# Graph network layers on one core: one gathered tile in five steps of sixteen, in place of four, loaded row by row by SyncE and ACT

### Which function is being tuned?

```python
src, dst = edge_index                       # 212,500 edges, 12,500 nodes
h = node_features @ enc_W + enc_b           # 64 features a node
for l in range(3):
    cat = jnp.concatenate([h[src], h[dst], edge_features], axis=-1)
    m = jax.nn.relu(cat @ msg_W1[l] + msg_b1[l]) @ msg_W2[l] + msg_b2[l]
    agg = jax.ops.segment_sum(m, dst, num_segments=n_nodes)
    h = _gru_cell(agg, h, gru_Wih[l], gru_Whh[l], gru_bih[l], gru_bhh[l])
y = jax.nn.relu(h @ ro_W1 + ro_b1) @ ro_W2 + ro_b2
return _layernorm(x + y, axis=-1)
```

### What was edited?

A layer's single tiles are those of steps 3, 6, 9, 12 and 15 of each sixteen (64 a layer, without the last step). SyncE and ACT still load 64 rows each of such a tile, but both in pieces of 16 rows, of which each has a place in the order of steps by `5 * m - 25 + 4 * q`; SyncE goes through those due for a group of steps before the group's inputs, ACT through those due in a step after that step's share of the GRU.

```diff
--- before.py
+++ after.py
@@ -63,10 +63,10 @@
 SINGLE_TILE = EDGE_TILES - 1
 SP_ROWS = 64
 PIECES = 4
-AHEAD_OF = 5
 PIECE = (128 - SP_ROWS) // PIECES
 SINGLE_SEMS = 4
-SINGLES = GROUPS - 1
+SINGLE_STEPS = [m for m in range(STEPS - 1) if m % 16 in (3, 6, 9, 12, 15)]
+SINGLES = len(SINGLE_STEPS)
 PAIRS = CHUNKS // 2
 X_PIECES = [(0, 1), (1, 4), (4, 9), (9, 14)]
 ENC_PAIRS = PAIRS + 1
@@ -175,8 +175,8 @@
         pre_all = sb("pre", [128, 2, EDGE_TILES, HID])
         pre = [pre_all[:, s] for s in range(2)]
         both = pre_all[:].rearrange("p s g f -> p (s g f)")
-        raw_nodes = zr[0:GROUPS, 0:128].bitcast(I32)
-        offsets = p_src[ROW_SLOTS].rearrange("p t f -> p (t f)")[0:GROUPS, 0:128].bitcast(I32)
+        raw_nodes = zr[0:SINGLES, 0:128].bitcast(I32)
+        offsets = p_src[ROW_SLOTS].rearrange("p t f -> p (t f)")[0:SINGLES, 0:128].bitcast(I32)
         first_i = both[0:STEPS // 2, 0:2 * BLOCKS * 128].bitcast(I32)
         first_rel = both[0:STEPS // 2, 2 * BLOCKS * 128:4 * BLOCKS * 128]
         msg = [sb(f"msg{s}", [128, EDGE_TILES, HID + 1]) for s in range(2)]
@@ -424,7 +424,7 @@
 
         def has_singles(m):
 
-            return m % GROUP == GROUP - 1 and m // GROUP < SINGLES
+            return m in SINGLE_STEPS
 
         def single_rows(eng, kind, l, m, first, n, landed):
 
@@ -433,7 +433,7 @@
             if k >= ROW_SLOTS:
                 eng.wait_ge(joined, k - ROW_SLOTS + 1)
             for at in range(first, first + n, PIECE):
-                here = offsets[m // GROUP:m // GROUP + 1, at:at + PIECE]
+                here = offsets[nth_single(0, m):nth_single(0, m) + 1, at:at + PIECE]
                 starts = nc.values_load_multi_w_load_instructions(
                     here, engines=(kind,), min_val=0, max_val=(NODES - 1) * ROW_BYTES,
                     skip_runtime_bounds_check_because="src holds nodes, and a row of the table is as long as the factor")[1]
@@ -441,16 +441,13 @@
                     eng.dma_start(p_src[k % ROW_SLOTS][p:p + 1, SINGLE_TILE, :].bitcast(U8),
                                   table[bass.ds(start, ROW_BYTES)].unsqueeze(0)).then_inc(landed[nth_single(l, m) % SINGLE_SEMS], 16)
 
-        def pieces_at(m):
-
-            due = [(m + AHEAD_OF - q, q) for q in range(PIECES)]
-            if m == 0:
-                due = [(GROUP - 1, q) for q in range(PIECES) if GROUP - 1 + q <= AHEAD_OF]
-            return [(at, q) for at, q in due if at < STEPS and has_singles(at)]
+        def pieces_between(a, b):
+
+            return [(m, q) for m in SINGLE_STEPS for q in range(PIECES) if a <= max(5 * m - 25 + 4 * q, 0) < b]
 
         def nth_single(l, m):
 
-            return l * SINGLES + m // GROUP
+            return l * SINGLES + SINGLE_STEPS.index(m)
 
         def chunk_stages(m):
 
@@ -638,7 +635,8 @@
                     if l == 0:
                         sp.wait_ge(offsets_made, 1)
                     for g in range(2, GROUPS):
-                        single_rows(sp, mybir.EngineType.SP, l, GROUP * (g - 2) + GROUP - 1, 0, SP_ROWS, sp_singles)
+                        for m, q in pieces_between(0 if g == 2 else 5 * (GROUP * (g - 1) - 6), 5 * (GROUP * g - 6)):
+                            single_rows(sp, mybir.EngineType.SP, l, m, PIECE * q, PIECE, sp_singles)
                         group_inputs(n0 + g, g)
                         group_windows(l, n0 + g, g)
                         if l == LAYERS - 1 and g % 2:
@@ -646,7 +644,8 @@
                         if l == 0 and g % 2:
                             shift_counts(g // 2 - 1)
                             chunk_nodes(g // 2 + 1)
-                    single_rows(sp, mybir.EngineType.SP, l, STEPS - 1 - GROUP, 0, SP_ROWS, sp_singles)
+                    for m, q in pieces_between(5 * (GROUP * (GROUPS - 1) - 6), 5 * STEPS):
+                        single_rows(sp, mybir.EngineType.SP, l, m, PIECE * q, PIECE, sp_singles)
                     if l == 0:
                         shift_counts(LOOPED - 1)
                         shift_counts(LOOPED)
@@ -1132,7 +1131,7 @@
                             windows_ahead(l, GROUPS * l + g, g)
                         for c, j in chunk_stages(m):
                             fast_chunk(l, c, j)
-                        for at, q in pieces_at(m):
+                        for at, q in pieces_between(5 * m, 5 * m + 5):
                             single_rows(act, mybir.EngineType.Activation, l, at, SP_ROWS + q * PIECE, PIECE, act_singles)
                     for c, j in END_STAGES[l == LAYERS - 1]:
                         fast_chunk(l, c, j)
@@ -1585,7 +1584,7 @@
         "x_pad": x,
         "x_halves": np.concatenate([pad(x, 2 * ENC_PAIRS * CHUNK)[:ENC_PAIRS * CHUNK].T, pad(x, 2 * ENC_PAIRS * CHUNK)[ENC_PAIRS * CHUNK:].T], 0),
         "src": src.transpose(2, 0, 1, 3).reshape(128, STEPS, EDGE_TILES),
-        "src_single": src[GROUP - 1::GROUP, BLOCKS - 1, :, RUN - 1],
+        "src_single": src[SINGLE_STEPS, BLOCKS - 1, :, RUN - 1],
         "dst": dst[place].transpose(2, 0, 1, 3).reshape(128, STEPS, EDGE_TILES),
         "dst_steps": dst.reshape(STEPS // 2, 2, STEP),
         "dst_first": dst[place][..., 0].reshape(STEPS // 2, 2 * BLOCKS * 128),
```

### Where does the old version spend its time?

How to read it: one execution, slowest core, us unless ns; L and a number is a source line. 1 busy time by engine, 2 the same in 40 slices (tenths; PEclk the granted TensorE clock), 3 DMA queues, 4 the chain that set the end, 5 groups by cost and what they waited for, 6 DMA issues and landing times.

```text
span 9804.2 us, 71434 instructions
## 1 busy us (share of the span) xinstructions
PE 2784.2 (28%) x6986; PEld 1521.9 (16%) x6986; DVE 3510.7 (36%) x4596; ACT 345.3 (4%) x542; POOL 4621.0 (47%) x4865
## 2 busy tenths in 40 slices
PE   2323232222332312222222222232223222222223
PEld 1111111111111111111111111111111111111111
DVE  2333333333333423333333333332333333333334
ACT  0000000000000000000000000000000000000001
POOL 5444444444444344444444444435544444444453
PEclk6555555555555555555555555555555555555555
DMA  3111111111111111111111111111111111111111
GB/s 83 31 31 31 31 30 31 31 29 29 31 31 31 29 29 31 28 30 30 30 30 30 30 30 30 30 29 29 31 30 30 31 30 30 31 30 31 30 31 24
DMA packets 350333, 307.50 MB, mean 31 GB/s; under 512 B 148483, under 2 KB 236553, under 8 KB 349463
## 3 DMA queue, kind: packets, MB, share of 16 engines
q0 software_dynamic: 155328, 159.81, 8.6%
q1 hardware_dynamic: 117167, 109.08, 3.9%
q10 hardware_dynamic: 77328, 33.96, 1.4%
HBM read 279.43 MB, written 22.83 MB: 31 GB/s over the span
## 4 chain that ended last, share of the span: by engine, by line
SPq 58%; issue 38%; DVE 2%; PE 1%; DMA 1%; ACT 0%; DVEq 0%; ACTq 0%
SPq L441 47%; SPq L437 7%; SPq L603 2%; SPq L594 1%; SPq L495 1%; DVE work_ps L1413 1%; SPq L591 1%; DVE folds L1429 0%; DVE p_src L1410 0%; DMA q_tab<-p_src 0%; DMA p_src<-p_tab 0%; SPq L610 0%; SPq L623 0%; DVE sums L1439 0%; PE bank L929 0%
## 5 line engine op out<-in xcount | busy, mean ns | idle before, releaser
L734 POOL DMA_INDIRECT p_src<-p_tab,idx_all x4830 | 4595.1, 951 | 5102.5 <-DVE work_ps L1413 3431.8
L885 PE MATMUL bank<-hot,folds 128*128 128x96 f32 x2496 | 643.4, 405 | 4125.8 <-issue 2409.0
L1410 DVE TENSOR_TENSOR p_src<-work_ps,p_src 128x512 f32<-128x512 f32 x624 | 427.1, 684 | 3535.6 <-DMA p_src<-p_tab 3090.1
L885 PEld LDWEIGHTS bank<-hot,folds 128*128 128x128 f32 x2496 | 517.3, 288 | 4388.5 <-issue 2565.4
L872 PE MATMUL work_ps<-w_edges,msg 128*128 128x512 f32 x1248 | 1094.3, 975 | 66.3 <-issue 34.5
L1424 DVE SCALAR_TENSOR_TENSOR work_ps<-work_ps,rel 128x1024 f32<-128x1024 f32 x624 | 768.8, 1232 | 21.5
L1413 DVE TENSOR_TENSOR work_ps<-p_src,bank 128x1024 f32<-128x1024 f32 x624 | 766.9, 1229 | 21.4
L1429 DVE TENSOR_REDUCE folds<-work_ps 128x256 f32<-128x1024 f32 x624 | 758.0, 1215 | 0.1
L882 PE MATMUL bank<-hot,counts 128*34 128x96 bf16 x416 | 68.4, 259 | 2234.8 <-issue 1153.7
L1439 DVE TENSOR_TENSOR sums<-bank,sums 128x96 f32 x624 | 158.3, 254 | 765.4 <-remote 572.8
L882 PEld LDWEIGHTS bank<-hot,counts 128*34 128x34 bf16 x416 | 27.0, 108 | 2355.7 <-issue 1232.0
(11 more groups left out here) (157 smaller groups left out, 1595.1 us busy)
## 6 DMA issues: line engine op xcount, KB each, us to landing
p_src<-p_tab ACTq DMA_DIRECT2D x9792, 0.2 KB
p_src<-p_tab SPq DMA_DIRECT2D x9792, 0.2 KB
p_src<-p_tab,idx_all POOLq DMA_INDIRECT x4830
msg<-in_edge_k SPq DMA_DIRECT2D x156, 256.0 KB
pick<-rel_tab SPq DMA_DIRECT2D x312, 96.0 KB
windows_sb<-q_tab ACTq DMA_DIRECT2D x312, 24.0 KB
windows_sb<-q_tab SPq DMA_DIRECT2D x312, 24.0 KB
pick<-q_tab ACTq DMA_DIRECT2D x312, 24.0 KB
```

The source lines that it names most:

```text
L734: pool.indirect_dma_start(out=p_src[r][0:rows, t, :], out_offset=None, in_=p_tab[l][0:NODES, :], in_offset=bass.IndirectOffsetOnAxis(ap=id ...
L885: last = nc.tensor.matmul(fold_ps, folds[:, b, :], hot_all[n % 2][:, s * BLOCKS + b, 1:WINDOW + 1], start=(b == 0), stop=(b == BLOCKS - 1))
L1410: nc.vector.tensor_tensor(rows, edge_ps[k % 2], rows, ALU.add).then_inc(with_edge, 1)
```

### How long did it take before?

| | before |
|---|---|
| time, median of 3 runs | 9813.08 us (9783.5 to 9827.24) |
| profiled execution, its own time | 9806.11 us |
| span of the profile | 9804.2 us |
| busy: PE, DVE, ACT, POOL | 28%, 36%, 4%, 47% |
| mean granted TensorE clock | 0.571 of full speed |
| row loads of SyncE and of ACT | 9,792 each |
| indirect gathers of GpSimd | 4,830 |

### Did it help?

New time over old: 1.0905, so slower.

The changed kernel takes 10,695.92 us (median of 8 runs, 10,683.54 to 10,713.56) against 9,810.83 us before (8 runs): ratio 1.0905, 95% interval 1.0892 to 1.0919. It is 885 us slower, for 2,496 more row loads on each of SyncE and ACT and 39 gathers fewer on GpSimd: 885 / 2,496 = 0.355 us for each row that was added.

What follows compares the result with a forecast made beforehand. SyncE's queue was taken to bound the kernel: 975 us for added rows less about 35 us for gathers gives +940; up to 0.53 us a row gives +1,300; +1,020 was taken, 10,830 us, range 10,560 to 11,230.

Steps and rivals of the forecast that it cites:

- SyncE's queue bounds the kernel: SyncE's queue ends the chain (58% own time, 38% issue); VectorE waits for its rows, GpSimd for VectorE (3431.8 us).
- the added rows fall into stretches without gathers: On SyncE and ACT, 2,496 added rows each go at the fast pace: 2,496 x 0.39 = 975 us.
- 35 us for the gathers: Credit for 39 removed GpSimd gathers: about 49 us of slow pace, in which rows now go at 0.39 us.
- +940: Net added time: 975 us for added rows, less about 35 us for removed gathers.
- +1,020: Added time finally taken, between net +940 and +1,300 us, giving 10,830 us.
- rows at up to 0.53 us: Row pace over a whole stretch without gathers, with loads and a burst's tail; it gives +1,300 us.
- two paces: Rows go slowly while GpSimd gathers (1.25 us each) and fast while it doesn't (0.39), read on ACT.
- dealing out the pieces more evenly wins nothing: The more even placing of row pieces gains nothing, since SyncE hardly waits as it is.
- it could turn out faster: Added rows fit into "issue" slack on SyncE, 39 gathers of 1.25 us fall away: 9,764 us; faster by over 0.5%: 0.04.

### Why was the prediction right, and where its terms were off?

The main cause: SyncE's queue issues rows nearly without a stop and ends last, and the change put 2,496 more rows on it, at 885 / 2,496 = 0.355 us each. That is shown from three sides. With five tiles in sixteen kept, but a quarter of their rows left out on both queues, the kernel took 9,576 us, 2.2% under the kernel before. With that quarter left out on ACT's queue alone it took 10,663 us, next to the 10,696 of the whole change; on SyncE's alone 10,046 us.

**That SyncE's queue bounds the kernel, and GpSimd and VectorE wait behind it: right.** It was read from a chain of 58% SyncE's queue and 38% "issue", with hardly a wait of SyncE's own. After the change it is 61% and 36%. The 39 gathers taken off GpSimd turned into its idle time (6,003 us against 5,103). The Trainium skill, Perfetto Trace Analysis, section "What 'DMA-bound' means", names as one of its kinds the sequencer of the issuing engine, seen as a track solid with DMA slices. The trace agrees that the sequencer is the limit: SyncE's instructions and the time between them fill 97% of the chain, while the DMA engines are busy for one tenth on the page's scale. Its track isn't DMA slices alone, as the loads and moves of row addresses lie between them.

**That the added rows fall into stretches without gathers and cost about what a row costs there: right, and over-sized.** The forecast added 2,496 x 0.39 = 975 us, took off 35 us for the gathers, and then went from +940 up to +1,020, to allow for rows at up to 0.53 us. No row showed the 0.53, and the +940 was the better one: with the 39 gathers at the 1.28 us each that leaving out 1,800 of them showed (50 us), the rows cost (885 + 50) / 2,496 = 0.375 us, close to the 0.41 read in the timeline after a burst. The step that was off is the add-on of 80 us.

**That rows have two paces, 0.39 us without gathers and 1.25 us with them: the wrong shape.** While GpSimd gathers without a stop, SyncE's rows slow down from 0.66 us each at the start of such a burst to over 2 us toward its end; 1.25 us was a mean over one stretch, on ACT. So the length of the bursts matters. With three gathers a step left out, all rows kept, the kernel took 8,369 us, where two fixed paces gave 9,140: 1.28 us less for each gather, though GpSimd idled 6,003 us. So an engine that idles that long still bears on the time, as its gathers slow down the queue that ends last.

**That dealing out the pieces more evenly wins nothing, as SyncE hardly waits: so it came out, but it can cost, which the forecast left out.** With the new order and four tiles in sixteen, so as many rows as before, the kernel took 9,922 us, 1.3% slower than before. The second layer gained 62 us and the third lost 159, with a chain over ACT's queue and waits that lead to ACT; that it is the new places of the pieces that hold ACT was not tried alone. In the changed kernel this isn't seen, as SyncE's queue is longer than all of it: there VectorE's sums waited 142 us for TensorE, in the run with four tiles 2,488. The forecast looked at SyncE's queue only and left out that ACT's is close behind it: in the kernel before, SyncE issued the last row of a shared tile a median 12.7 us after ACT issued its own, in the changed kernel 42.6 us. With SyncE's rows cut below those of before, ACT held the kernel at 10,046 us.

**That it could turn out faster, if "issue" in the chain were slack: not so.** That share is SyncE's own time between two DMAs; rows added to it came out at full price.

### What carries over to other kernels?

Before work is moved from an engine that looks busy (GpSimd, 47%) to a queue that looks idle, read the queue's own rows in the order of time: a queue that issues without a gap is full, however little "busy" it shows. Price a moved tile at the queue's pace there, 64 rows x 0.355 = 22.7 us on SyncE, against the 1.26 us that GpSimd's gather of all 128 rows takes. Of two queues that share a tile, only the later one counts until it is relieved, and then the other is next. The Trainium skill, DMA: Bandwidth & Descriptors, section "Rules for kernel authors", asks to coalesce many small transfers into one large one. The trace agrees: half a tile row by row takes 18 times as long as the whole tile in one gather (22.7 / 1.26).

### What did the runs show of the hardware that was not expected?

SyncE's DMAs slow down more and more while GpSimd issues indirect gathers one right behind the other, and recover after such a burst. In one burst of 29 us of the kernel after, a row took 0.66 us at first and 2.1 to 4.2 us from its middle on. Over all its bursts of ten or more gathers, the starts of SyncE's rows are a median 0.32 us apart in a burst's first 4 us, 2.10 us from 8 to 12 us and 2.80 us from 20 us on; outside bursts it is 0.32 again. It isn't the DMA issues alone. The register moves of the same line show it too (kernel before, by line: duration in ns, least, median, longest):

```profile
L441 SPq MOVE p_src<-p_tab x9792: 2/29/1408, 108.9 to 9744.3; - x200
L441 SPq DMA_DIRECT2D p_src<-p_tab x9792: 2/228/1408, 109.6 to 9744.3; - x200
```

The longest are equal, 1.41 us, so whole instructions of SyncE are held up. The DMA engines are not full meanwhile: in that one burst they were busy for 17% (9% in the idle stretch behind it). What SyncE waits for in these stretches no run here tells.
